# Attention with one projection per head pair, DMA for the swapped halves and the row maxima, and V products in two groups

## Chip, core, metric

The kernel runs on one core of one Trainium2 chip. The metric is the device time of one execution in microseconds, the median over runs. The program is one launch: a layer norm stage, an attention stage over 16 sequences with the routing of the feed-forward stage woven in, and the feed-forward stage itself.

## The reference

```
x (16, 512, 256);  xn = layernorm(x)
attention(xn):  h = layernorm(xn)*scale + bias
   c_q = h @ w_down_q.T ; c_kv = h @ w_down_kv.T          (latent width 128)
   q, k, v = up projections, 16 heads of 64
   q, k = rope(q), rope(k):  e' = e*cos - o*sin,  o' = e*sin + o*cos   (e, o: even and odd elements)
   out = softmax(q k^T / 8) v @ w_out.T + xn
ffn(xn):  8 experts, balanced assignment by top-k of scores, gelu MLP 256-1024-256
result = x + attention(xn) + ffn(xn)
```

## The kernel before

The attention stage runs over sequences `b` of 512 tokens and, within one, over 8 pairs of heads `p`; `g = 8 b + p` counts pairs. All five engines run the same nest (`each_pair`, `body`) and meet through semaphores; there is no planner, the order on each engine is that of its code. 14 sequences run in a hardware loop, two at a time, the last two are written out.

Three pairs are in flight. In `body` of pair `g` TensorE makes the scores and V products of `g`, the row maxima of `g + 1` and the projections of `g + 2`.

- `project` (L471): three float32r matmuls (high and low parts) of a 128-column weight slice with the latents into the one PSUM tile `xb`. It is called four times a pair: `qA`, `qB`, `kA`, `kB`, where B is the same projection with the even and odd weight columns swapped. `rotate` (L872, VectorE) multiplies A by `cos` and B by `sin`, `sum_q` and `sum_k` (L993, L1000, GpSimd) add the two.
- `rounded` and `rounded_k` (L653, L667, ScalarE): `qC` gets each head's rounded q in its own half of the partitions and, by a second cast (L662), in the other half as well; `kA` gets rounded k, `kB` a second copy of it (L670). `k_rest` and `q_rest` (L857, L864, and L988 on GpSimd) put what rounding lost into the other half of `kA` and into `qD`.
- `maxima` (L483): four times two matmuls of q with k into the one two-bank tile `mb`; `reduce` (L868, VectorE) takes the negated row maxima. `maxima_rows` (L499) transposes these to 8 rows, `row_maxima` (L881, VectorE) spreads them over 8 rows of `qD` with the mask `own`; against rows of ones in `kB` they are subtracted inside the score matmuls.
- `scores` (L503) into a ring of two tiles, `exps` (L673, ScalarE), `times_v` (L518) into the one bank `po`, `add_half` (L1007, GpSimd) adds probabilities in twos, `denominators` (L529) sums them by ones through `xb`, then `den_rows`, `reciprocals` and `normalise` (L888 to L906, VectorE) write `oT`. After the 8 pairs `out_pair` (L553) multiplies by `wo` into `mb`.
- Routing: VectorE runs one step a pair (`route_first`, `route_second`) in 13 of every 16 pairs; `total` (L538) sums counts over partitions through `xb`.

TensorE's order within a pair (L579 to L605) is S0 S1 M0 qA M1 S2 qB M2 S3 kA total M3 kB MR V0 V1 V2 D V3, with S scores, M maxima, MR `maxima_rows`, V `times_v`, D `denominators`. In pair 4 the next sequence's transposes (`transpose_z`), in pair 5 its `latents` follow MR. SP (L404) only moves the residual rows in and out and loads the next sequence.

## Time and profile before

| | us |
|---|---|
| median of 3 runs | 3391.04 |
| lowest and highest | 3381.88, 3404.98 |
| the profiled execution | 3401.81 |
| its span, first to last instruction | 3400.0 |
| TensorE, VectorE busy | 2886.4, 2308.9 |
| ScalarE, GpSimd busy | 1463.6, 1518.0 |
| granted TensorE clock, mean | 0.954 |

Busy time is that of an engine's instructions; the idle time before an instruction is put down to what released it. Most matmuls have 512 columns; a float32 product appears as two matmuls.

### The profile page before, as it was taken

What the parts mean: (1) busy time and instruction counts of PE and PEld (TensorE: products, weight loads), DVE (VectorE), ACT (ScalarE), POOL (GpSimd) and SP (SyncE); (2) the same over time, 40 slices, a digit from 0 to 9 for tenths busy, and PEclk for the clock granted to TensorE, in tenths of its full rate; (3) what the DMA queues carried; (4) which work ended last, traced back from release to release, by engine and by line L of the source; (5) the groups of instructions that cost most, each with busy time, mean ns of one, the idle gap of its engine ahead of it and who ended that gap; (6) DMA issues with size and microseconds to landing.
All of it is one profiled execution on the core that took longest, in us unless ns stands there. A gap on an engine that the chain in (4) does not pass through costs nothing. (4 is left out here: it accounts for less than half of the span.)

```text
span 3400.0 us, 40779 instructions
## 1 busy us (share of the span) xinstructions
PE 2886.4 (85%) x12466; PEld 1801.7 (53%) x12466; DVE 2308.9 (68%) x3526; ACT 1463.6 (43%) x1959; POOL 1518.0 (45%) x945
## 2 busy tenths in 40 slices
PE   4578888888888888888888888888888998598887
PEld 1244545454545454545454545454545454477777
DVE  4468686868686858685868586868686757265665
ACT  3445454535454545454535354545444544122322
POOL 2135353435353535343535343535343757444543
PEclk8789999999999999999999999999999999799999
DMA  6300000000000000000000000000000000323231
GB/s 229 136 1 7 13 7 14 7 13 7 14 7 13 7 14 7 13 7 14 7 13 7 14 7 13 7 14 7 13 7 13 7 13 1 96 83 108 82 109 38
DMA packets 77829, 100.81 MB, mean 30 GB/s; under 512 B 16689, under 2 KB 60593, under 8 KB 77361
## 3 DMA queue, kind: packets, MB, share of 16 engines
q1 hardware_dynamic: 67248, 72.97, 6.6%
q0 software_dynamic: 10368, 25.21, 2.3%
q8 instruction: 109, 1.79, 0.2%
q14 instruction: 104, 0.84, 0.1%
HBM read 64.57 MB, written 33.59 MB: 29 GB/s over the span
## 5 line engine op out<-in xcount | busy, mean ns | idle before, releaser
L1012 POOL TENSOR_TENSOR at_halves<-at_probs 128x1024 f32<-128x1024 f32 x256 | 608.4, 2377 | 546.6 <-ACT at_probs L678 393.6
L678 ACT ACTIVATE at_probs<-at_ring 128x1024 f32<-128x1024 f32 x512 | 511.8, 1023 | 645.1 <-PE at_ring L514 645.1
L870 DVE TENSOR_REDUCE at_mx<-at_maxima 128x2 f32<-128x1024 f32 x512 | 618.8, 1209 | 110.8 <-PE at_maxima L496 110.6
L524 PE MATMUL at_out<-at_probs,at_V 128*64 128x512 f32 x2048 | 507.3, 618 | 0.0
L496 PE MATMUL at_maxima<-at_kA,at_qC 128*128 128x512 f32 x1024 | 374.7, 448 | 155.8 <-DVE at_mx L870 127.8
L513 PE MATMUL at_ring<-at_qC,at_kA 128*128 128x512 f32 x1024 | 430.3, 420 | 0.8 <-ACT at_V L688 0.3
L514 PE MATMUL at_ring<-at_qD,at_kB 72*128 72x512 f32 x1024 | 414.1, 404 | 0.0
L991 POOL TENSOR_TENSOR at_qD<-at_qr,at_qC 64x512 fp32r<-64x512 f32 x128 | 184.6, 1442 | 461.6 <-ACT at_kA L665 461.4
L861 DVE TENSOR_TENSOR at_kA<-at_kr,at_kA 64x512 fp32r<-64x512 f32 x256 | 193.1, 754 | 245.4 <-ACT at_kA L665 227.2
L496 PEld LDWEIGHTS at_maxima<-at_kA,at_qC 128*128 128x128 f32 x1024 | 171.4, 198 | 294.4 <-DVE at_mx L870 165.3
L998 POOL TENSOR_TENSOR at_qr<-at_rot 128x512 f32<-128x512 f32 x128 | 164.2, 1283 | 285.7 <-DVE at_rot L878 285.7
L513 PEld LDWEIGHTS at_ring<-at_qC,at_kA 128*128 128x128 f32 x1024 | 201.0, 196 | 146.2 <-issue 96.8
L524 PEld LDWEIGHTS at_out<-at_probs,at_V 128*64 128x64 f32 x2048 | 139.8, 141 | 250.6 <-issue 233.5
L665 ACT CAST at_kA<-at_kr 64x512 fp32r<-64x512 f32 x256 | 157.9, 617 | 264.8 <-POOL at_kr L1005 262.8
L1253 PE MATMUL ff_ps_o<-ff_w,ff_hh 128*128 128x256 f32 x1536 | 210.3, 288 | 39.8 <-DVE ff_hh L1331 39.8
L534 PE MATMUL at_mixed<-at_halves,ones 128*64 128x512 f32 x1024 | 241.6, 592 | 0.0
L688 ACT COPY at_V<-at_ring 128x1024 f32<-128x1024 f32 x64 | 64.9, 1014 | 388.7 <-PE at_ring L438 388.7
L1253 PEld LDWEIGHTS ff_ps_o<-ff_w,ff_hh 128*128 128x128 f32 x1536 | 201.8, 192 | 55.8 <-DVE ff_hh L1331 48.0
L557 PE MATMUL at_maxima<-at_wo,at_oT 128*128 128x256 f32 x1024 | 225.3, 381 | 0.0
L514 PEld LDWEIGHTS at_ring<-at_qD,at_kB 72*128 72x128 f32 x1024 | 200.3, 196 | 41.1
L878 DVE TENSOR_TENSOR at_rot<-at_mixed,at_cos 128x512 f32<-128x512 f32 x256 | 177.0, 691 | 55.7 <-PE at_mixed L438 50.1
L557 PEld LDWEIGHTS at_maxima<-at_wo,at_oT 128*128 128x128 f32 x1024 | 193.2, 190 | 38.6 <-issue 13.0
(165 smaller groups left out, 4836.2 us busy)
## 6 DMA issues: line engine op xcount, KB each, us to landing
rows_scratch<-ln_zb SPq DMA_DIRECT2D x16, 1024.0 KB, 8.6
at_zr<-rows_scratch SPq DMA_DIRECT2D x32, 512.0 KB, 3.4
ff_raw<-in_w SPq DMA_DIRECT2D x16, 1024.0 KB, 8.2
ln_x<-in_x SPq DMA_DIRECT2D x16, 512.0 KB, 3.4
rows_scratch<-at_zr SPq DMA_DIRECT2D x16, 512.0 KB, 3.1
raw_wq<-in_wq SPq DMA_DIRECT2D x1, 1024.0 KB
raw_wk<-in_wk SPq DMA_DIRECT2D x1, 1024.0 KB
at_wo<-in_woT SPq DMA_DIRECT2D x1, 1024.0 KB
```

The source lines that it names most:

```text
L496: last = T.matmul(mb[:, i], qC[:, par, head, q * P:(q + 1) * P], kA[:, par, head], start=True, stop=True)
L513: T.matmul(slot[:, head], kA[:, par, head, keys], qC[:, par, head], start=True, stop=False)
L514: last = T.matmul(slot[:, head], kB[0:DH + MROWS, par, head, keys], qD[0:DH + MROWS, par, head], start=False, stop=True)
L524: last = T.matmul(po[head * DH:(head + 1) * DH], V[:, kt, h * DH:(h + 1) * DH], probs[:, p % 2, kt, head], start=(kt == 0), stop=(kt == TQ ...
L534: last = T.matmul(xb[head * DH:(head + 1) * DH], t["ones"][:, 0:DH], halves[:, half, head], start=(half == 0), stop=(half == 1))
L557: last = T.matmul(mb[:, q // 2, (q % 2) * D:(q % 2 + 1) * D], oT[:, p, q * P:(q + 1) * P], wo[:, p], start=(p == 0 and q % 2 == 0), stop=( ...
L678: A.activation(probs[:, p % 2, kt], ring[ring_local(b, "S", p, kt) % 2][:], ACT.Exp, scale=SCALE).then_inc(ring_read, 1)
L861: V_.tensor_tensor(kA[o, par, head], kr[s], kA[s, par, head].bitcast(F32), ALU.subtract).then_inc(alo_ready, 1)
L870: V_.tensor_reduce(mx[:, 2 * j:2 * j + 2], mb[:], AX.X, ALU.max, negate=True).then_inc(m_read, 1)
L991: G.tensor_tensor(qD[0:DH, p % 2, 0], qr[0:DH], qC[0:DH, p % 2, 0].bitcast(F32), ALU.subtract).then_inc(qlo_ready, 1)
L1012: G.tensor_tensor(halves[:, half], probs[:, p % 2, 2 * half], probs[:, p % 2, 2 * half + 1], ALU.add).then_inc(halves_added, 1)
L1253: last = T.matmul(acc(q), xx, ww, start=(f == 0 and m == 0 and q % 2 == 0), stop=(f == NF - 1 and m == 2), skip_group_check=True)
```

## The change

1. q and k are projected once each (`WHAT` has two entries, the swapped weight columns are gone, `wq` and `wk` are half as wide). `rotate` multiplies the one projection by `cos` and by `sin` in one instruction of 1024 elements (`turns`). SP then copies the sine product by DMA to the neighbouring partitions, two DMAs each (`cross`), and the sums read `rot` and `crossed`.
2. The second copies of q and k (`qC`'s other half, `kB`) are made by SP's DMAs (`stack`), two for each head, instead of ScalarE's casts.
3. The row maxima go from PSUM into `mrows` by a ScalarE copy (`maxima_copied`) and by one DMA (`spread_maxima`) into one row of `qD`; `row_maxima`, `own` and the 8 rows are gone, the second score matmul has 65 rows instead of 72.
4. TensorE's order is S0 S1 M0 q S2 M1 k V0 V1 M2 S3 total M3 MR V2 D V3.
5. SP runs this for every pair; its loads of the next sequence and of the residual move to pairs 0 and 5.

```diff
+            def cross(n, what, g):
+                w, done, summed = (0, q_crossed, qr_ready) if what == "q" else (1, k_crossed, kr_ready)
+                sp.wait_ge(x_read, n + 1)
...
+                    sp.wait_ge(summed, g)
...
+                sp.dma_start(crossed[0::2, w], rot[1::2, w, 1]).then_inc(done, 16)
+                sp.dma_start(crossed[1::2, w], rot[0::2, w, 1]).then_inc(done, 16)
+            def stack(g, p, head):
...
+                sp.wait_ge(hi_ready, 2 * g + head + 1)
...
+                sp.dma_start(qC[o, par, head].bitcast(F32), qC[s, par, head].bitcast(F32)).then_inc(q_stacked[head], 16)
+                sp.dma_start(kB[0:DH, par, head].bitcast(F32), kA[s, par, head].bitcast(F32)).then_inc(k_stacked[head], 16)
+            def spread_maxima(g, p):
+                sp.wait_ge(m_copied, g + 1)
...
+                sp.dma_start(qD[DH:DH + 1, p % 2].rearrange("o h (t n) -> o (h t) n", t=TQ).bitcast(F32),
+                             mrows[:].bitcast(F32)).then_inc(m_rows, 16)
...
+                for p in range(PAIRS):
+                    g = PAIRS * b + p
+                    if not last or p + 1 < PAIRS:
+                        for head in range(2):
+                            stack(g + 1, p + 1, head)
+                    if not last or p + 2 < PAIRS:
+                        for what in ("q", "k"):
+                            cross(x_at(xs, (what, p + 2)), what, g + 2)
+                    if not last or p + 1 < PAIRS:
+                        spread_maxima(g + 1, p + 1)
...
                 if j == 0 and p:
-                    pe.wait_ge(m_rows, g)
+                    pe.wait_ge(m_copied, g)
...
                 if j % 2 == 0:
                     pe.wait_ge(alo_ready, 2 * g + head + 1)
+                    pe.wait_ge(q_stacked[head], 16 * (g + 1))
...
                 if kt == 0:
-                    pe.wait_ge(m_rows, g + 1)
+                    pe.wait_ge(m_rows, 16 * (g + 1))
                     pe.wait_ge(qlo_ready, 2 * g + 2)
-                    pe.wait_ge(kb_ready, g + 1)
+                    for head in range(2):
+                        pe.wait_ge(k_stacked[head], 16 * (g + 1))
...
                     scores(b, g, p, 0)
                     scores(b, g, p, 1)
                     mxs(0)
-                    proj("qA")
+                    proj("q")
+                    scores(b, g, p, 2)
                     mxs(1)
-                    scores(b, g, p, 2)
-                    proj("qB")
+                    proj("k")
+                    times_v(b, g, p, 0)
+                    times_v(b, g, p, 1)
                     mxs(2)
                     scores(b, g, p, 3)
-                    proj("kA")
                     if ("total", p) in X[xs[1]]:
                         total(xs, i, p)
                     mxs(3)
-                    proj("kB")
...
-                    for kt in range(TQ - 1):
-                        times_v(b, g, p, kt)
+                    times_v(b, g, p, 2)
                     denominators(b, xs, g, p)
                     times_v(b, g, p, TQ - 1)
...
+            def maxima_copied(g):
+                act.wait_ge(mt_full, g + 1)
...
+                A.copy(mrows[:], mb[0:MROWS, 0, 0:P]).then_inc(m_copied, 1)
...
                 A.copy(qC[s, par, head], qr[s])
-                A.copy(qC[o, par, head], qr[s])
...
                     exps(b, g, p, 3)
+                    if nxt:
+                        maxima_copied(g + 1)
...
-                V_.tensor_tensor(rot[:, (0 if q else 2) + (what[1] == "B")], xb[:], (sin if what[1] == "B" else cos)[:],
+                V_.tensor_tensor(rot[:, 0 if what == "q" else 1], xb[:].unsqueeze(1).broadcast_to([P, 2, S]), turns[:],
                                  ALU.mult).then_inc(x_read, 1)
...
                     red(0)
-                    turn("qA")
+                    turn("q")
                     if p:
                         reciprocals(xs, g - 1, p - 1)
+                        normalise(b, last, g - 1, p - 1)
                     red(1)
-                    if p:
-                        normalise(b, last, g - 1, p - 1)
-                    turn("qB")
+                    turn("k")
                     red(2)
-                    turn("kA")
                     if ("total", p) in X[xs[1]]:
                         take_total(xs, p)
                     red(3)
-                    turn("kB")
-                    if nxt:
-                        row_maxima(g + 1, p + 1)
...
-            def sum_q(n, g):
-                pool.wait_ge(x_read, n + 1)
+            def sum_q(g):
+                pool.wait_ge(q_crossed, 32 * (g + 1))
```

## Rows read from the trace of the kernel before

**Rows 1.** The page, part 1: busy time, share of the span and instructions.

```profile
PE 2886.4 (85%) x12466; PEld 1801.7 (53%) x12466; DVE 2308.9 (68%) x3526; ACT 1463.6 (43%) x1959; POOL 1518.0 (45%) x945
```

**Rows 2.** Groups by line: shapes, count, busy us, mean ns, idle before.

```profile
L870 DVE TENSOR_REDUCE at_mx<-at_maxima 128x2 f32<-128x1024 f32 x512 | 618.8, 1209 | 110.8 <-PE at_maxima L496 110.6
L1012 POOL TENSOR_TENSOR at_halves<-at_probs 128x1024 f32<-128x1024 f32 x256 | 608.4, 2377 | 546.6 <-ACT at_probs L678 393.6 <-PE at_mixed L438 152.5
L678 ACT ACTIVATE at_probs<-at_ring 128x1024 f32<-128x1024 f32 x512 | 511.8, 1023 | 645.1 <-PE at_ring L514 645.1
...
L861 DVE TENSOR_TENSOR at_kA<-at_kr,at_kA 64x512 fp32r<-64x512 f32 x256 | 193.1, 754 | 245.4 <-ACT at_kA L665 227.2 <-DVE at_rt_cnt L765 13.4 <-DVE at_rt_cnt L787 1.6
...
L878 DVE TENSOR_TENSOR at_rot<-at_mixed,at_cos 128x512 f32<-128x512 f32 x256 | 177.0, 691 | 55.7 <-PE at_mixed L438 50.1
...
L1005 POOL TENSOR_TENSOR at_kr<-at_rot 128x512 f32<-128x512 f32 x128 | 162.8, 1272 | 92.8 <-DVE at_rot L878 92.8
...
L662 ACT CAST at_qC<-at_qr 64x512 fp32r<-64x512 f32 x256 | 158.1, 618 | 3.0
...
L884 DVE TENSOR_TENSOR at_qD<-at_maxima,at_own 8x1024 fp32r<-8x1024 f32 x128 | 155.7, 1216 | 4.9 <-PE at_maxima L501 0.9
```

**Rows 3.** Timeline, ordinary pair with routing: start, us, engine, line, [idle before].

```profile
1428.12 0.50 PE L513 MATMUL at_ring<-at_qC,at_kA 128*128 128x512 f32 x1
...
1430.77 1.22 DVE L870 TENSOR_REDUCE at_mx<-at_maxima 128x2 f32<-128x1024 f32 x1 [0.26 <-PE at_maxima L496]
...
1434.66 0.67 DVE L906 TENSOR_TENSOR at_oT<-at_out,at_rec 128x512 f32<-128x512 f32 x1
1434.87 0.72 PE L496 MATMUL at_maxima<-at_kA,at_qC 128*128 128x512 f32 x2 [0.45 <-DVE at_mx L870]
...
1440.36 0.27 PE L501 MATMUL at_maxima<-ident,at_mx 128*8 128x128 f32 x1 [0.62 <-DVE at_mx L870]
1440.56 2.79 PE L524 MATMUL at_out<-at_probs,at_V 128*64 128x512 f32 x12
...
1445.87 0.50 PE L513 MATMUL at_ring<-at_qC,at_kA 128*128 128x512 f32 x1
```

**Rows 4.** Timeline of VectorE: reciprocal transposes in pairs 4, 5, 6, 7.

```profile
1487.83 0.71 DVE L899 STREAM_TRANSPOSE at_rec<-at_rec_col 128x512 f32<-128x512 f32 x1
...
1507.11 0.71 DVE L899 STREAM_TRANSPOSE at_rec<-at_rec_col 128x512 f32<-128x512 f32 x1
...
1527.80 0.71 DVE L899 STREAM_TRANSPOSE at_rec<-at_rec_col 128x512 f32<-128x512 f32 x1
...
1544.35 0.71 DVE L899 STREAM_TRANSPOSE at_rec<-at_rec_col 128x512 f32<-128x512 f32 x1
```

**Rows 5.** Timeline, first pair of a sequence (pair 0), and a DMA issue.

```profile
1404.18 0.37 SPq L406 DMA_DIRECT2D at_zr<-rows_scratch  x1
...
1405.17 0.47 PE L513 MATMUL at_ring<-at_qC,at_kA 128*128 128x512 f32 x1
...
1407.50 0.62 ACT L665 CAST at_kA<-at_kr 64x512 fp32r<-64x512 f32 x1
...
1412.53 1.22 PE L496 MATMUL at_maxima<-at_kA,at_qC 128*128 128x512 f32 x2 [2.21 <-DVE at_mx L870]
```

**Rows 6.** Timeline, V products of another ordinary pair of that sequence.

```profile
1476.05 4.47 PE L524 MATMUL at_out<-at_probs,at_V 128*64 128x512 f32 x12
```

**Rows 7.** Windows there: stretch, length, busy by engine, granted clock, DMA.

```profile
1476.00:1480.50 4.50, 4.50 (x15) 1.43 (x16) 4.07 (x11) 2.66 (x5) 2.53 (x2) 0.62 0.00 0
```

**Rows 8.** DMA issues: count, KB each, median us from issue to landing.

```profile
at_zr<-rows_scratch SPq DMA_DIRECT2D x32, 512.0 KB, 3.4
...
ff_b<-in_b SPq DMA_DIRECT2D x8, 128.0 KB, 4.2
...
ident<-in_ident SPq DMA_DIRECT2D x1, 64.0 KB, 1.9
```

**Rows 9.** Timeline, transpose of the first maxima, ahead of the loop.

```profile
193.08 0.38 PE L501 MATMUL at_maxima<-ident,at_mx 128*8 128x128 f32 x1 [1.32 <-DVE at_mx L870]
```

141 lines of the change are left out of this document (74 added, 67 removed).

## The prediction

> **What bounds the kernel now.** I read the page first, then the groups by line, then the timeline of single head pairs. The page shows TensorE busy 85% and VectorE 68% [rows 1], which alone names no bound. 2,450 of the 3,400 us go into 16 sequences of 8 head pairs, so the unit is the pair, counted here from the first score matmul of one pair (S0) to that of the next. In an ordinary pair with routing work it takes 1445.87 - 1428.12 = 17.75 us [rows 3]. It has two halves. In the first, up to the transpose of the maxima (MR, at 12.24), VectorE and TensorE take turns: there is one tile of maxima and one `xb`, so a product waits for a reduction and a reduction for a product. The 36 big matmuls of this half would need some 8.5 us at 0.235 us apart (the eight of S0 and S1 and two of the maxima fill the 2.65 to reduction 0, the last one's 0.4 and a start of 0.1 included). In the second, from MR on, TensorE runs 24 matmuls with V and ones without a gap, 5.5 us. So the path is: S0, S1 (2.0 us), first maxima, the chain of VectorE to the fourth reduction, MR, then matmuls of V. A pair without routing takes 1544.35 - 1527.80 = 16.55 [rows 4]: routing itself lies beside the second half, but its `total`, between two users of `xb`, costs 1.2.
>
> **The change, part by part.** Times below count from S0 of an ordinary routed pair; durations are rows' [rows 2, 3].
>
> *Removed.* Six of twelve projection matmuls (1.4 us of TensorE, most in its gaps); four casts of 0.62 on ScalarE (2.5 us); the 1.22 us `row_maxima` on VectorE, which lies behind MR, beside V products. Two turns of 1024 elements replace four of 512. The trace has 1024 elements read from PSUM at 1.21 and 1.22 us (lines 870, 884), so I price a turn at 1.21; the other bound is the old pair of turns, 1.38.
>
> *VectorE's chain, new.* Reduction 0 starts at 2.65, as now. Reduction 0 1.21, turn q 1.25 with its gap, reciprocal and transpose 1.0, normalise 0.67: ends at 6.75. Reduction 1 to 7.9, turn k to 9.15. Meanwhile the first two V products (eight matmuls at 0.218, the spacing behind MR: 5.51 less 0.3 over 24; 1.85 with their start) overwrite `po` and so wait for normalise: 6.8 to 8.65. The third maxima stand behind them, data at 9.3; this costs only 0.15. Reduction 2 ends 10.5. The fourth maxima wait for it, 0.05 + 0.72 + 0.05, so reduction 3 runs 11.35 to 12.55, MR at 12.6. `total` is now beside reduction 2 and waits for nobody. So the first half grows by 0.4: a full-width turn q and k both stand ahead of reduction 3, where the fourth old turn stood behind it.
>
> *Second half.* 16 matmuls instead of 24, 3.5 + 0.25 us: S0 returns at 16.4. **Pair: 17.75 to 16.4 with routing (-1.35), 16.55 to 16.4 without (-0.15).**
>
> *The new path of q and k.* Nine DMA issues per pair on SP, which now has two in a whole sequence but for the store; at 0.37 each [rows 5] 3.3 us of 16.4. SP takes them in program order: behind a waiting `stack` stand both crossings, behind them the spread. At the end of a sequence its wait for the added output stands ahead of pair 1's stacks, but those need a round that comes seven us later. The fourth exp ends 11.3, GpSimd's second half sum (2.38) 13.7, `sum_k` (1.27) 15.0, ScalarE's round of head 0 15.65, of head 1 16.9. Then head 0's copy of q must land before the first maxima of the next pair, 16.4 + 2.0 = 18.4: issue at 15.75 leaves 2.65. Crossings: q issued 5.2 and 5.6, wanted by 10.0 (`sum_q` stands ahead of the second half sum on GpSimd); k 9.2 and 9.6, wanted by 13.7, so 4.1 or more is allowed. Spread: MR, its 0.27 and as much again to the reader, then ScalarE's copy of 8 rows (not in the trace; between 0 and a cast's 0.62, I take 0.3): 13.5, wanted at 16.4: 2.9 allowed. That copy waits on ScalarE for MR with the next rounds behind it; they need `sum_k` at 15.0 anyway. The new wait of the first maxima for the copy of q has projection q and the third scores behind it, so a late landing shifts the whole first half. VectorE's own chain to reduction 0 (round of head 1 at 16.9, rests of k and q 1.4, transpose 0.71) is ready 0.2 before the path's 19.05: nearly a second bound.
>
> *The price of a landing.* No row shows SBUF to SBUF. 64 KB landed in 1.9, 512 KB in 3.4, 128 KB, queued behind large loads, in 4.2 [rows 8]. By the straight line between the first two, 128 KB takes 2.1; I take 2.2, as two are issued together into an otherwise almost empty queue. Bounds 1.9 and 4.2. At 2.2 all is hidden, the copy of q by 0.45 us under the matmuls of the second half and the two first scores. Beyond 2.65 each us is a us per pair.
> The Trainium skill (DMA: Bandwidth & Descriptors, Anatomy of one DMA) gives about 2.0 us fixed plus bytes over 436 GB/s, fitted on another issue path; as an estimate from that page 128 KB takes 2.3, where the row of that size has 4.2. By the page the sum stands, by the row it becomes the slow rival below.
>
> *Pairs 4 and 5* hold the next sequence's transposes and latents; ScalarE does their evictions ahead of the rounds. Now 19.28 and 20.69 [rows 4]. New: the chain over ScalarE binds (transposes to 13.9; eviction and cast of 1024 elements, 2.5 with their starts by line 678's 1.02; four rounds 2.5; on VectorE the second rest of k, that of q and the transpose, 0.7 each; less the 2.65 of a frame): 18.3; latents likewise 19.9. Gains 1.0 and 0.8.
>
> *Pair 0*: 22.95 now, from 1405.17 [rows 5] to 1428.12. ScalarE must copy V first, so round 0 ends late; without one cast it ends 1407.50, head 0's copy lands 9.8, reduction 0 at S0 + 5.35. No normalise here, so MR at 14.45, S0 at 18.2. But TensorE fell to half clock in this stretch, after it had waited 2.21 (the two maxima took 1.22 there [rows 5], 0.72 elsewhere), and it will wait as long for the copy: 1.7 us more (a fall at the head of twelve V matmuls made 2.79 into 4.47 [rows 3, 6]). 19.95, gain 3.0; 4.7 if the clock holds.
>
> *Before the loop*: two rounds and two splits of the weights lose 1024 of 2048 elements each, at least half of the 1.2 us that 1024 cost elsewhere; I take 2 us. Four projections fewer, each three matmuls at twice 0.235 and a turn of 0.69 in series, 8.4 us, less a crossing and what a turn grows by, 3.4: MR at about 188 instead of 193.08 [rows 9], 5 us. The feed-forward stage is untouched.
>
> **The sum.** Seven pairs of sequences have routing: per two sequences 8 ordinary routed pairs. 56 x 1.35 = 76; 24 unrouted (14, and 10 in the last two sequences) x 0.15 = 4; pairs 4, 14 x 1.0 = 14; pairs 5, 14 x 0.8 = 11; pairs 0, 16 x 3.0 = 48; start 7. Total 160. The profiled execution took 3401.8, its span 3400.0, so 3242; the median of the runs, 3391.0, lies 0.3% under it: 3231.
>
> **Rivals.** *Landing in between, 3.3 us* (nearer to the 512 KB row). The first maxima wait to 15.75 + 3.3: pair 17.0. Routed gain 0.75 x 56 = 42, unrouted loss 0.45 x 24 = -11, pairs 4 and 5 about 0, pairs 0 2.3 x 16 = 37, start 4: 72, so 3319. For it: two DMAs at a time and half the partitions; against: the 64 KB row at 1.9.
>
> *The other side: the copy of q is the new bound, landing 4.2*, the row of its very size. Pair 17.9: routed -8 (loss 0.15 x 56), unrouted 1.35 x 24 = -32, pairs 4 and 5 about -1 each, -31, pairs 0 +27, start +3: 41 lost, 3432. It decides from about 3.9 us on. Against: that row's queue was full of 1 MB loads, here it is empty but for one 512 KB load in pairs 0 and 5.
>
> *The clock.* New idle of TensorE: 0.95 before the V products, 1.3 before MR. Of ordinary pairs some already lose the clock behind such gaps: 0.62 granted [rows 7] and 4.47 us for the twelve V matmuls [rows 6], 1.7 on that pair, about once in a sequence. If every pair did, 104 more x 1.68 = 175: 3406, no change; half of them 3319. Against: the gaps of now (0.45 and 0.62 [rows 3], several in a row) are filled by V products, and the stretches around the new ones are dense.
> The Trainium skill (TensorE: Matmul & The Clock Gate, What's actually happening) says the throttle is the default and activity releases it; six matmuls fewer speak for this rival. The rows only show that a fall follows thin stretches, and most ordinary pairs of now at full clock.
>
> *More comes out*: the clock holds in pairs 0 (27 us) and gaps close: 3190.
>
> **Chances.** Forecast 0.60 (3231, own range 3190 to 3280), landing in between or half the clock lost 0.18 (3319), more than forecast 0.08, clock in every pair 0.05 (3406), copy bound 0.09 (3432). The range runs from the case above to between 3319 and the next: 3180 to 3340, which leaves out the last two, 0.14, and some of the first. About 1% is what a measurement of this kernel can tell, 3357 to 3425: faster 0.82, same 0.07, slower 0.11.
>
> **What would show it.** Right: S0 to S0 at 16.4 in ordinary pairs, routed or not; MR near 12.6; V products starting right at normalise's end; crossings and stacks landing in 2.0 to 2.5; first maxima released by VectorE or TensorE's order, not by a DMA; turns of 1.2 us. Wrong: first maxima or S0 waiting for a DMA (landing rivals; the wait gives the landing time), 0.43 us between matmuls in most pairs (clock), turns near 1.4 or a GpSimd sum that waits for its crossing, or a wait of SP that holds up a stack.

## The result and the profile after

The changed kernel takes 3487.24 us (median of 4 runs, 3458.52 to 3497.92) against 3398.01 for the kernel before on the same chip: a ratio of 1.0255, 95% interval 1.0177 to 1.0333. It is slower, by 1.8 to 3.3%. The forecast of 3231 us and its range, 3180 to 3340, are both missed.

The profiled execution took 3480.45 us, its span 3478.7, mean granted clock 0.926 (before 0.954). The page, part 1, and its groups by line, then the part on DMA issues (count, KB each, us to landing); they answer to [rows 1, 2, 8]:

```profile
PE 2803.3 (81%) x11698; PEld 1703.5 (49%) x11698; DVE 2296.0 (66%) x3142; ACT 1169.0 (34%) x1575; POOL 1524.3 (44%) x945
...
L730 ACT ACTIVATE at_probs<-at_ring 128x1024 f32<-128x1024 f32 x512 | 513.1, 1025 | 1097.3 <-PE at_ring L568 1096.4
...
L923 DVE TENSOR_REDUCE at_mx<-at_maxima 128x2 f32<-128x1024 f32 x512 | 622.8, 1216 | 256.2 <-PE at_maxima L549 255.5
...
L914 DVE TENSOR_TENSOR at_kA<-at_kr,at_kA 64x512 fp32r<-64x512 f32 x256 | 251.4, 982 | 263.6 <-ACT at_kA L723 244.6
...
L930 DVE TENSOR_TENSOR at_rot<-at_mixed,at_turns 128x1024 f32<-128x1024 f32 x256 | 312.4, 1220 | 38.0 <-PE at_mixed L490 34.0
...
at_crossed<-at_rot SPq DMA_DIRECT2D x512, 128.0 KB, 2.0
at_qC<-at_qC SPq DMA_DIRECT2D x256, 128.0 KB, 2.2
at_kB<-at_kA SPq DMA_DIRECT2D x256, 128.0 KB, 2.4
```

Every engine works less or the same. One row stands out: the rest of k (line 914, 861 before) costs 982 ns on the mean instead of 754 [rows 2], with the same shape and the same data. The turn (1220) and the landings (2.0 to 2.4) are what the prediction took. The timeline of an ordinary routed pair, which answers to [rows 3]:

```profile
1988.50 0.50 PE L567 MATMUL at_ring<-at_qC,at_kA 128*128 128x512 f32 x1
...
1991.16 1.23 DVE L923 TENSOR_REDUCE at_mx<-at_maxima 128x2 f32<-128x1024 f32 x1 [1.30 <-PE at_maxima L549]
...
1994.58 0.69 DVE L951 TENSOR_TENSOR at_oT<-at_out,at_rec 128x512 f32<-128x512 f32 x1
...
1995.33 1.94 PE L578 MATMUL at_out<-at_probs,at_V 128*64 128x512 f32 x8 [0.67 <-DVE at_oT L951]
...
2001.30 0.27 PE L554 MATMUL at_maxima<-ident,at_mx 128*8 128x128 f32 x1 [1.32 <-DVE at_mx L923]
...
2005.09 0.50 PE L567 MATMUL at_ring<-at_qC,at_kA 128*128 128x512 f32 x1
```

Counted from S0: reduction 0 at 2.66, normalise to 6.77, V products to 8.77, MR at 12.80, the next S0 at 16.59. The prediction had 2.65, 6.75, 8.65, 12.6 and 16.4. This is the shortest kind; most ordinary routed pairs take 16.8 us, where the kernel before takes 17.7, so 0.9 to 1.15 of the forecast 1.35 us came. The loss is elsewhere, and the starts of all pairs, read from the timelines of both kernels, say where. Four stretches of the span:

| stretch | before | after | after less before |
|---|---|---|---|
| to the first S0 | 200.7 | 197.2 | -3.5 |
| 14 looped sequences | 2405.7 | 2427.8 | +22.1 |
| last two, to the last output stage | 293.1 | 351.7 | +58.7 |
| from there to the end | 500.6 | 502.0 | +1.4 |

And the mean S0 to S0 of each pair over the 14 looped sequences, in us (pair 7 with its output stage and the V stage):

| | p0 | p1 | p2 | p3 | p4 | p5 | p6 | p7 and output |
|---|---|---|---|---|---|---|---|---|
| before | 22.8 | 18.1 | 18.3 | 18.3 | 18.9 | 20.8 | 17.5 | 37.0 |
| after | 18.9 | 18.8 | 16.8 | 17.1 | 19.3 | 23.9 | 22.2 | 36.3 |

Pairs 0, 2, 3 and 7 bring 7.3 us per sequence; pairs 1, 4, 5 and 6 take 8.8 back, pairs 5 and 6 alone 7.8. Below, the first sequence of each two in the loop is called even, the second odd; their routing steps differ.

**In the loop: VectorE beside GpSimd.** Pair 5 of an even sequence, S0 at 1330.32 and 26.2 us long, in the timeline:

```profile
1329.60 2.39 POOL L1025 TENSOR_TENSOR at_hs<-at_h,at_hs 128x1024 fp32r<-128x1024 f32 x1 [1.78 <-ACT at_hs L695]
...
1330.59 3.62 DVE L914 TENSOR_TENSOR at_kA<-at_kr,at_kA 64x512 fp32r<-64x512 f32 x2 [1.44 <-ACT at_kA L723]
...
1333.84 2.58 POOL L1050 TENSOR_TENSOR at_halves<-at_probs 128x1024 f32<-128x1024 f32 x1 [0.17 <-ACT at_probs L730]
...
1334.14 2.82 DVE L919 TENSOR_TENSOR at_qD<-at_qr,at_qC 64x512 fp32r<-64x512 f32 x1
...
1336.89 0.70 DVE L938 STREAM_TRANSPOSE at_rec<-at_mixed 128x512 f32<-128x512 f32 x1
...
1337.65 0.79 PE L488 MATMUL at_mixed<-at_cl,at_wq 128*128 128x512 f32 x1 [4.00 <-DVE at_rec L938]
```

The two rests of k take 3.62 instead of 1.4, the rest of q 2.82 instead of 0.68. The latter starts 0.30 behind the start of GpSimd's half sum and ends 0.54 behind its end (1336.42), which is what one would see if it stood until GpSimd was done and then ran. `den_rows` is queued behind it, so `xb` comes free late, TensorE stands 4.00 us ahead of the projection of q, and the matmuls behind that run at the lower level of the clock (0.63 us each in the timeline, 0.40 elsewhere; granted 0.76 in the 7 us from 1338). The Trainium skill (SBUF — State Buffer, Who interferes with whom) says that a VectorE instruction with two SBUF inputs and a GpSimd instruction that reads SBUF exclude each other for the whole of the one that came first, and that `tensor_reduce` never takes part. The trace agrees: the 512 reductions (line 923) lie between 1.18 and 1.23 us, half sums beside them or not.

Over the 14 looped sequences the rests of k and q (224 and 112, means 1004 and 951 ns in the groups below) stand 102 us above their shortest times of 0.684 and 0.680; in the kernel before it is 17 us, and none of its rests of q is longer than 0.685. It holds for the smallest operations. The answer on line 815, a routing step of 128x7 elements that mostly meets GpSimd's `sum_k` (ns, min/median/max):

```profile
L815 DVE TENSOR_TENSOR at_rt_cand<-cand_bits,at_rt_cur x77: 157/1199/1279, 215.6 to 2503.7; 128x7 int32<-128x7 int32 x77
```

One input is no protection in itself: the routing's `tensor_scalar` on line 832 (128x64, one input tile) takes 1.23 us where it meets `sum_k`, that on line 834, of the same shape, 0.25.

**In the last two sequences: scatters beside crossings.** There GpSimd issues 64 indirect scatters of the routed order, 4 or 5 a pair. The timeline of one crossing of q, the last two rows of it those of the sum and of the next first maxima, then the DMA issues and the software queue of 2625 to 2976:

```profile
2671.29 0.59 SPq L420 DMA_DIRECT2D at_crossed<-at_rot  x1
...
2675.16 3.67 SPq L420 DMA_DIRECT2D at_crossed<-at_rot  x1
...
2680.00 1.26 POOL L1037 TENSOR_TENSOR at_qr<-at_rot,at_crossed 128x512 f32<-128x512 f32 x1 [11.10 <-DMA at_crossed<-at_rot]
...
2690.80 1.19 PE L549 MATMUL at_maxima<-at_kA,at_qC 128*128 128x512 f32 x2 [3.18 <-DMA at_qC<-at_qC]
```

```profile
q0 software_dynamic: 1888, 0.03, 0.4%
...
at_crossed<-at_rot SPq DMA_DIRECT2D x56, 128.0 KB, 4.2
at_qC<-at_qC SPq DMA_DIRECT2D x30, 128.0 KB, 4.6
...
order_scratch<-token_ids,at_rt_ge POOLq DMA_INDIRECT x60, 8.8
```

This crossing was issued by 2671.3 and is used at 2680.0, 8.7 us later instead of 2.0; the median landing is twice that of the loop, the longest 13.7 us (2.9 in the loop). It is not GpSimd that is late here: it stood idle 11.10 us ahead of this sum, and 95.2 us ahead of the 14 sums of q in this stretch, each time for the crossing. The kernel before issued the same scatters and had in its pairs no use of a DMA's result but the load of the next rows.

### The profile page after: what moved, and what is told of

Same layout as the page of the kernel before. It is cut to its first block and busy times, and to the rows that moved or that the text cites. A ratio compares the mean times of both kernels' runs of the same rounds, so it can differ in the third digit from the quotient of the medians.

```text
span 3478.7 us, 41492 instructions
## 1 busy us (share of the span) xinstructions
PE 2803.3 (81%) x11698; PEld 1703.5 (49%) x11698; DVE 2296.0 (66%) x3142; ACT 1169.0 (34%) x1575; POOL 1524.3 (44%) x945
## 3 DMA queue, kind: packets, MB, share of 16 engines
q1 hardware_dynamic: 151200, 206.73, 20.2%
## 5 line engine op out<-in xcount | busy, mean ns | idle before, releaser
L1050 POOL TENSOR_TENSOR at_halves<-at_probs 128x1024 f32<-128x1024 f32 x256 | 620.6, 2424 | 535.7 <-ACT at_probs L730 438.7
L578 PE MATMUL at_out<-at_probs,at_V 128*64 128x512 f32 x2048 | 543.5, 631 | 50.4 <-DVE at_oT L951 50.4
L549 PE MATMUL at_maxima<-at_kA,at_qC 128*128 128x512 f32 x1024 | 375.5, 450 | 123.0 <-DMA at_qC<-at_qC 45.9
L914 DVE TENSOR_TENSOR at_kA<-at_kr,at_kA 64x512 fp32r<-64x512 f32 x256 | 251.4, 982 | 263.6 <-ACT at_kA L723 244.6
L568 PE MATMUL at_ring<-at_qD,at_kB 65*128 65x512 f32 x1024 | 423.8, 414 | 0.0
L1037 POOL TENSOR_TENSOR at_qr<-at_rot,at_crossed 128x512 f32<-128x512 f32 x128 | 164.0, 1281 | 500.5 <-DMA at_crossed<-at_rot 500.5
L930 DVE TENSOR_TENSOR at_rot<-at_mixed,at_turns 128x1024 f32<-128x1024 f32 x256 | 312.4, 1220 | 38.0 <-PE at_mixed L490 34.0
L588 PE MATMUL at_mixed<-at_halves,ones 128*64 128x512 f32 x1024 | 276.3, 662 | 19.9 <-POOL at_halves L1050 19.7
L578 PEld LDWEIGHTS at_out<-at_probs,at_V 128*64 128x64 f32 x2048 | 126.6, 139 | 277.6 <-issue 171.3
L568 PEld LDWEIGHTS at_ring<-at_qD,at_kB 65*128 65x128 f32 x1024 | 204.5, 200 | 42.3
L1367 DVE CAST ff_hh<-ff_h 128x512 fp32r<-128x512 f32 x128 | 115.1, 899 | 133.7 <-ACT ff_h L1337 133.7
```

Source lines behind the costliest of these rows:

```text
L549: last = T.matmul(mb[:, i], qC[:, par, head, q * P:(q + 1) * P], kA[:, par, head], start=True, stop=True)
L568: last = T.matmul(slot[:, head], kB[0:DH + 1, par, head, keys], qD[0:DH + 1, par, head], start=False, stop=True)
L578: last = T.matmul(po[head * DH:(head + 1) * DH], V[:, kt, h * DH:(h + 1) * DH], probs[:, p % 2, kt, head], start=(kt == 0), stop=(kt == TQ ...
L588: last = T.matmul(xb[head * DH:(head + 1) * DH], t["ones"][:, 0:DH], halves[:, half, head], start=(half == 0), stop=(half == 1))
L914: V_.tensor_tensor(kA[o, par, head], kr[s], kA[s, par, head].bitcast(F32), ALU.subtract).then_inc(alo_ready, 1)
L930: V_.tensor_tensor(rot[:, 0 if what == "q" else 1], xb[:].unsqueeze(1).broadcast_to([P, 2, S]), turns[:], ALU.mult).then_inc(x_read, 1)
```

## The experiments

Each ran on the chip beside the kernel before; ratios are to that with the 95% interval. A pair's length is S0 to S0, a mean over the loop if not said otherwise. Two theories, one for each half of the loss: GpSimd stands in VectorE's way (loop), scatters delay the crossings (last two). The rival to both was that the late pairs are late for their own work and for the clock. The four runs of the changed kernel lie between 3458.5 and 3497.9 us, so 10 to 25 us more or less than its median is within their spread; such a difference is called open below.

### e1: keep the first half sum off the rests

```diff
 def add_half(b, xs, g, p, half, nxt):
+    if half == 0 and nxt:
+        pool.wait_ge(qlo_ready, 2 * g + 4)
```

> The changed kernel with one wait more: GpSimd starts the first half sum of a pair only when VectorE has done its rest of q for the next pair (q_rest). Theory (GpSimd beside VectorE): VectorE's operations between two SBUF tiles stretch while GpSimd works, 0.68 to 2.8 us for q_rest beside a half sum, and that starves the projection of q behind den_rows. Then q_rest is 0.7 us in every pair, the second pair of an even sequence falls from 20.5 to 17 us, the pairs that start late lose 1 to 3 us each, and the time is 3370 to 3430 us. Rival (DMA): the rests stretch because the stacking transfers, which are new, move through the same tiles; then q_rest keeps its 2.8 us in those pairs, the half sums only come later, and the time is 3487 us or 10 to 30 us more.

3431.6 us (1.0103, 1.0058 to 1.0147), 56 below the changed kernel. The groups by line of VectorE in 200 to 2600, first of the changed kernel, then of this one:

```profile
L914 DVE TENSOR_TENSOR at_kA<-at_kr,at_kA 64x512 fp32r<-64x512 f32 x224 | 225.0, 1004 | 169.3 <-ACT at_kA L723 150.4 <-DVE at_rt_cnt L818 13.5 <-DVE at_rt_cnt L840 1.6
L919 DVE TENSOR_TENSOR at_qD<-at_qr,at_qC 64x512 fp32r<-64x512 f32 x112 | 106.5, 951 | 0.0
```

```profile
L914 DVE TENSOR_TENSOR at_kA<-at_kr,at_kA 64x512 fp32r<-64x512 f32 x225 | 226.3, 1006 | 159.5 <-ACT at_kA L723 140.7 <-DVE at_rt_cnt L818 13.4 <-DVE at_rt_cnt L840 1.6
L919 DVE TENSOR_TENSOR at_qD<-at_qr,at_qC 64x512 fp32r<-64x512 f32 x113 | 77.1, 682 | 0.0
```

The rest of q, which the wait protects, is at 682 ns everywhere; the rests of k, which it doesn't, are unchanged. The stacking transfers are still there, so the DMA rival is out. Pair 6 fell from 22.2 to 19.9, pair 5 only to 23.1. Pair 1 fell from 18.8 to 17.0, but pair 0 rose from 18.9 to 20.9, so the two together take the same 37.8. In the profiled executions the loop has 35 us of the gain (2427.8 to 2393.1), about what the rests of q lost in length (30 us).

### e2 and e3: the low parts on VectorE, and both edits

```diff
 ...
-                    if p == 4 and not last:
-                        rest(hs[:, 1], h32[:], hs[:, 0], hhi_ready, b + 2, hlo_ready)     # GpSimd; cl's likewise
+                    if p == 4 and not last:                                               # VectorE, behind route_second
+                        low_part(hs[:, 1], hs[:, 0], hhi_ready, b + 2, hlo_ready)
```

> The changed kernel with the two low parts of a sequence (hs and cl, 128x1024, 2.4 us each on GpSimd, behind pair 4 and pair 5) computed by VectorE behind its work of that pair instead. Theory (GpSimd beside VectorE): the two rests of k in pair 5 (3.62 us for two beside GpSimd's 2.39 us) come back to 1.4, GpSimd's q_rest and half sum come 2.4 us earlier, and pairs 5 and 6 fall from about 26.8 and 20.7 us (even) and 22 and 24 (odd) to 20 to 21 and 18 to 19, which is 90 to 140 us over the sequences: 3350 to 3400 us. Rival (the late pairs are late for their transposes, their latents and the granted clock, and the low parts ride along): VectorE only takes on 2 x 1.1 us per sequence, time 3487 to 3520 us.

> The changed kernel with both edits: the first half sum of a pair waits for VectorE's rests, and VectorE computes the low parts. Theory (GpSimd beside VectorE): the excess of pairs 1, 4, 5 and 6 over the ordinary ones is mostly gone, 10 to 14 us per sequence for 14 sequences, 140 to 200 us: 3290 to 3350 us, below the kernel before (3398). Rival (other causes): 3470 to 3530 us.

3474.8 us (1.0237, 1.0194 to 1.0279) and 3437.3 (1.0115, 1.0071 to 1.0159): 12 below the changed kernel (open), and 6 above e1. A miss. VectorE now does 1.23 us of low part between ScalarE's cast and the routing step, and in the even pair 5 the rests start 3.2 us behind S0 instead of 0.3. In e2 they then meet the half sum there; in e3, which has the wait, all three are back at 0.68 to 0.69 us, and the pair still takes 25.7 to 25.9. So it is not the length of the rests that counts but when the last of them ends. VectorE has no room for the work; moving it there trades one delay for another.

### e4: all scatters behind the last pair

```diff
-                    if last_two:
-                        k = PAIRS * odd + p
-                        scatter_order(...)
             each_pair(pool, body)
+            scatter_order(range(NT))
```

> The changed kernel with the 64 indirect scatters of the order, which stand 4 or 5 to a pair in the last two sequences, all issued behind the last pair on GpSimd. Theory (scatters beside crossings): the transfers that cross q and stack q share the DMA engines with the scatters, land after 8.7 and 5.3 us instead of 2.0 and 2.2, and cost the last two sequences 59 us against before. With the scatters gone from the pairs their landings are 2.0 to 2.4 us and their pairs 16.6 to 17 us as in the loop (the last two sequences shorter by 50 to 60 us up to the last pair), while 64 scatters of 1.26 us each, 81 us, stand in the open behind it: 3500 to 3525 us in all. Rival (GpSimd's issuing itself is late, its queue and not the DMA engines): the landings keep their 5 to 9 us, or the sums were late for GpSimd; then the pairs still get shorter, but the crossings were at most 2.5 us where no scatter preceded them.

3510.95 us (1.0335, 1.0292 to 1.0378), 24 above the changed kernel, the expected size though open by the spread. The DMA issues of its last two sequences (2640 to 2930):

```profile
at_crossed<-at_rot SPq DMA_DIRECT2D x56, 128.0 KB, 2.0
at_qC<-at_qC SPq DMA_DIRECT2D x28, 128.0 KB, 2.2
at_kB<-at_kA SPq DMA_DIRECT2D x28, 128.0 KB, 2.4
```

Without scatters the landings are those of the loop. The last two sequences take 309.5 us instead of 351.7 (before 293.1). So 42 of the 59 us are the scatters, with the time that GpSimd needs to issue them (about 1.0 us each, ahead of its rest of q), which no run separates from what they do to the transfers. Of the 16 that remain, 11 are in the even pairs 5 and 6, which collide as in the loop (26.2 and 20.6 us, before 19.6 and 16.6). The 64 scatters in the open add 73 us at the end.

### e5, e6, e7: VectorE's queue rearranged

e5 gives both rests of q to GpSimd. e6 moves `den_rows` to the front of VectorE's pair:

```diff
+                    if p:
+                        den_rows(xs, g - 1, p - 1)
                     route_first(i, xs, last_two, PAIRS * odd + p)
                     if nxt:
                         k_rest(g + 1, p + 1, 0)
```

e5's edit is below; e7 has both and `route_first` behind `turn("q")`.

```diff
-                        q_rest(g + 1, p + 1)                         # VectorE, in the loop
 def q_rest(g, p, both):                                              # GpSimd
     ...
+        pool.wait_ge(hi_ready, 2 * g + 2)
+        G.tensor_tensor(qD[0:DH, p % 2, 1], qr[DH:P], qC[DH:P, p % 2, 1].bitcast(F32), ALU.subtract).then_inc(qlo_ready, 1)
```

> The changed kernel with the rest of q of both heads on GpSimd (in the loop; in the last two sequences VectorE keeps its head), each waiting for the one before it, ahead of the half sums. Theory (VectorE is the second bound, and what GpSimd stretches counts whole): VectorE loses 0.68 us per pair, 2.8 where a half sum lay beside it, and the projection of q, which waits for den_rows behind it, starts that much sooner: pair 1 back at 17, pairs 4 to 6 1 to 3 us shorter, 3390 to 3430 us, at least as much as the wait of the run before it gave (3432). Rival (the half sums, now 1.3 us later, hold the denominators): pairs of 17 to 18 everywhere, 3490 to 3560 us.

> The changed kernel with VectorE's den_rows of the pair before moved from behind the rests of k and q to the front of its pair, ahead of the routing step. It frees the bank in which the projection of q is built. Theory (the order on VectorE starves TensorE): in the late pairs TensorE stands 3.3 to 4.0 us ahead of the projection of q for den_rows; that wait goes, the clock stays, and pairs 1 and 4 to 6 lose 1 to 4 us each, 60 to 110 us over 14 sequences: 3375 to 3430 us. Rival (the reduction of the first maxima, also behind the rests, ends last, so TensorE waits as long at the next place): each pair within 0.7 us of before, 3475 to 3500 us.

> The changed kernel with three edits: both rests of q on GpSimd in the loop, den_rows first on VectorE, and the first routing step of a pair (1.2 + 0.6 + 0.6 us ahead of the rests of k) moved behind the turn of q. Theory (VectorE's chain from the last reduction of a pair to the first of the next is what TensorE waits for, and the clock falls behind it): that chain loses 3.1 us and the wait for den_rows goes; the late pairs come to their own length, 16.6 plus 1.1 for the transposes, 16.6 plus 5 for the latents, 17 to 18 for pair 6: 3290 to 3370 us. Rival (the late pairs are late by ScalarE's normalisation and TensorE's own work): 3440 us or more.

3464.0 (1.0192, 1.0155 to 1.0229), 3680.4 (1.0811, 1.0767 to 1.0855) and 3677.3 (1.0814, 1.0776 to 1.0852). e5 takes 23 us off (open), less than e1, a miss: pair 1 falls to 17.3 and pair 5 to 21.6, but pair 4 rises from 19.3 to 21.2. e6 and e7 are wrong by 250 us and more, and e6 shows why in its timeline (S0 at 1287.40):

```profile
1269.06 2.92 POOL L1050 TENSOR_TENSOR at_halves<-at_probs 128x1024 f32<-128x1024 f32 x1 [1.38 <-ACT at_probs L730]
...
1269.77 2.77 DVE L914 TENSOR_TENSOR at_kA<-at_kr,at_kA 64x512 fp32r<-64x512 f32 x1
...
1286.66 0.72 DVE L938 STREAM_TRANSPOSE at_rec<-at_mixed 128x512 f32<-128x512 f32 x1 [3.10 <-PE at_mixed L588]
...
1287.41 1.75 DVE L914 TENSOR_TENSOR at_kA<-at_kr,at_kA 64x512 fp32r<-64x512 f32 x2
```

The denominators are nearly TensorE's last matmuls of a pair, so `den_rows` at the front waits 3.10 us for them with the rests of k behind it. These slip into the half sum, where one alone takes 2.77, and the next pair loses again: pair 2 takes 22.8 us on the mean, 24.0 at worst. Of these orders, rests first is the best.

### e8 and e11: the two V groups, undone and alone

```diff
                     proj("k")
-                    times_v(b, g, p, 0)
-                    times_v(b, g, p, 1)
                     mxs(2)
 ...
-                    times_v(b, g, p, 2)
+                    for kt in range(TQ - 1):
+                        times_v(b, g, p, kt)
```

That is e8, on the changed kernel. e11 does the reverse to the kernel before, behind `proj("qB")`.

> The changed kernel with the first group of the products with V (key tiles 0 and 1, 1.94 us in each pair) moved back from amid the maxima to the end of the pair, on TensorE alone. By the prediction's sum the two groups fill TensorE's waits for the maxima; undone, an ordinary pair goes from 16.6 to about 17.7 to 18.5 us, which is 110 to 200 us: 3560 to 3680 us. Theory (VectorE's tail, the stretch from a pair's last reduction to its next rests, is what broke): the 1.94 us at the end of the pair give VectorE its slack back, ordinary pairs go to 17.7 to 18 but the late ones stop losing 3 to 7 us: 3430 to 3530 us.

> The kernel before with one part of the change alone: the products of key tiles 0 and 1 with V (1.94 us) moved from the end of a pair to behind the second projection of q, amid the maxima. By the prediction's working the group fills waits for the reductions: the pair goes from 17.75 to 16.5 to 17.2 us, 3280 to 3350 us. Rival (the tail of a pair is where VectorE makes its maxima row, its routing step and its rests, and loses its cover): the rests of k and with them the next pair's maxima are late, pairs of 18 to 20, 3420 to 3600 us.

| | V in one group | V in two |
|---|---|---|
| projections and maxima as before | 3400 (before) | 3630.5 (e11), 1.0675, 1.0649 to 1.0702 |
| single projections, DMA | 3654.3 (e8), 1.0754, 1.0713 to 1.0796 | 3487.2 (changed) |

Each half of the change alone costs 6.8 to 7.5%, together 2.6%. e8's time is as expected, though its ordinary pair is not (17.7 to 18.5 expected); e11 lies outside both of its forecasts. The timeline of e8, then that of e11:

```profile
1353.05 0.50 PE L567 MATMUL at_ring<-at_qC,at_kA 128*128 128x512 f32 x1
...
1361.19 0.70 PE L549 MATMUL at_maxima<-at_kA,at_qC 128*128 128x512 f32 x2 [1.98 <-DVE at_mx L922]
...
1366.11 4.75 PE L578 MATMUL at_out<-at_probs,at_V 128*64 128x512 f32 x12
...
1373.36 0.50 PE L567 MATMUL at_ring<-at_qC,at_kA 128*128 128x512 f32 x1
```

```profile
996.10 0.50 PE L513 MATMUL at_ring<-at_qC,at_kA 128*128 128x512 f32 x1
...
1004.71 1.94 PE L524 MATMUL at_out<-at_probs,at_V 128*64 128x512 f32 x8 [0.98 <-DVE at_oT L907]
...
1007.35 1.22 DVE L871 TENSOR_REDUCE at_mx<-at_maxima 128x2 f32<-128x1024 f32 x1 [2.10 <-PE at_maxima L496]
...
1012.08 0.27 PE L501 MATMUL at_maxima<-ident,at_mx 128*8 128x128 f32 x1 [0.61 <-DVE at_mx L871]
...
1015.87 0.50 PE L513 MATMUL at_ring<-at_qC,at_kA 128*128 128x512 f32 x1
```

In e8 MR stands at 12.76, as in the changed kernel: the group cost nothing there, because it fills a wait (1.98 us ahead of the third maxima). Without it TensorE stands, the clock falls (granted 0.83 over this pair), and the 12 V matmuls take 4.75 us instead of 2.79 [rows 3]: 20.31 us, and in 3.7 more than 16.6 the clock has as large a part as the 1.94 us of the group. In e11 MR moves from 12.24 to 15.98: with four turns in VectorE's queue the group waits 0.98 for normalise and the third maxima behind it, so VectorE idles 2.10. The prediction priced the two halves together, which for the ordinary pair holds within 0.4 us; they are not two gains that can be had apart.

### e9: hs's parts off pair 5's rests

With e1's wait:

```diff
-                A.copy(hs[:, 0], h32[:]).then_inc(hhi_ready, 1)      # ScalarE, in normed
 ...
-                    if p == 4 and not last:                          # GpSimd
-                        rest(hs[:, 1], h32[:], hs[:, 0], hhi_ready, b + 2, hlo_ready)
 ...
                     exps(b, g, p, 1)
+                    if p == 5 and not last:
+                        hs_cast(b + 1, ring_at(b, "z"))
 ...
                     add_half(b, xs, g, p, 0, nxt)                    # GpSimd
+                    if p == 5 and not last:
+                        rest(hs[:, 1], h32[:], hs[:, 0], hhi_ready, b + 2, hlo_ready)
```

> The changed kernel with the wait of the first half sum for VectorE's rests, and with the high part of hs (ScalarE, 1.05 us) and its low part (GpSimd, 2.39 us) moved from ahead of pair 5's rounding to behind its second exponential and its first half sum. Theory (VectorE beside GpSimd in pair 5): the two rests of k there, 3.62 us beside hs's low part, come back to 1.4 and start 1 us sooner, the projection of q no longer waits 1.8 us for den_rows and the clock does not fall behind it: pair 5 from 22 to 25 us to 20.5 to 22, 14 times 1.5 to 3 us, 3385 to 3410 us against 3432 with the wait alone. Rival (pair 5 is late for the latents and for VectorE's routing step): pair 5 within 0.7 us of before, 3425 to 3445 us.

3402.6 us (1.0014, 0.9994 to 1.0034), 85 below the changed kernel. Pair 5 fell from 23.1 in e1 to 20.4, and that is before's 20.8 again. The loop takes 2358.9 us, 34 less than in e1.

### e10: fewer scatters per pair

```diff
+                        at = [0] + [2 * n for n in range(15)] + [46]
+                        scatter_order(range(at[k], at[k + 1] if k < 15 else NT))
```

> The same with the 64 scatters dealt out differently: two per pair instead of four or five from the second pair of the last two sequences on, 18 in the last pair but one and 18 in the last, which cross nothing. Theory (scatters beside transfers on the DMA engines): the landings of the crossings in those pairs fall from 8.7 to 4 to 6 us, the last two sequences lose 20 to 40 us of their 59 over before, of which up to 20 come back as scatters in the open at the end: 5 to 30 us below the run without it. Rival (one scatter ahead of a crossing delays it as much as five): within 8 us of it, or above.

3421.9 us (1.0067, 1.0043 to 1.009), 19 above e9. Half right: from their first S0 to the last output stage the last two sequences took 20.6 us less (323.2 against 343.8), as expected. But 36 scatters in two pairs without crossings kept GpSimd 45 us, mostly in the open.

### e12: the wait of e1 in the kernel before

```diff
+    if half == 0 and nxt:
+        pool.wait_ge(qlo_ready, 2 * g + 4)
```

> The kernel before with the wait of the first half sum for VectorE's rest of q. A control of the first run of this set, where the same wait took 56 us from the changed kernel. Theory (GpSimd and VectorE collide only where the changed kernel's rests come late): no change, within 0.5%, 3380 to 3410 us. Rival (both kernels carry the same collisions, and the change only inherited them): 30 to 60 us less here too, 3330 to 3370 us.

3390.4 us (0.9988, 0.9964 to 1.0011): no change. The kernel before has nothing for this wait to remove: its 128 rests of q take 0.679 to 0.685 us as they are. The run shows that the wait is free there, not that a collision would be.

### e13 and e14: one GpSimd addition beside the rests

```diff
                     if nxt:
                         q_rest(g + 1, p + 1)
+                    if p in (2, 3):
+                        pool.wait_ge(x_full, x_at(xs, ("den", p - 1)) + 1)
+                        G.tensor_tensor(halves[:, 0], turns[:], turns[:], ALU.add).then_inc(extra, 1)
+                        pool.wait_ge(extra, extra_at(b, p))
```

> The changed kernel with one GpSimd operation more in pairs 2 and 3 of each sequence, which are ordinary ones of 16.6 to 17 us: an addition of two constant tiles, 128x1024, 2.35 us, behind its rest of q and ahead of the first half sum (whose tile it writes, to be overwritten), so that it runs beside VectorE's rests of k and q. It takes no data from anybody. Theory (GpSimd beside VectorE's operations between SBUF tiles is the cause by itself): the rests, 1.7 and 0.68 us there now, take 3.5 to 4.5 together, the projection of q waits for den_rows behind them, the clock falls in some, and pairs 2 and 3 go to 19 to 24 us: 32 pairs by 2.5 to 7, 3570 to 3700 us. Rival (the half sums are only 1 us later and VectorE is not touched): rests unchanged, pairs within 0.5 us, 3485 to 3505 us.

> The kernel before with the same GpSimd addition in pairs 2 and 3 of each sequence. Theory (in the kernel before 5.5 us of products and denominators lie between the transpose of the maxima and the next scores, so its rests end well ahead of need): the rests stretch where the addition meets them, but the pairs lose under 1 us each, 3395 to 3430 us. Rival (it is as tight as the changed one): pairs 2 and 3 lose 2 us or more, 3460 us or more.

3575.7 us (1.052, 1.05 to 1.0541) and 3427.5 (1.0082, 1.0063 to 1.0101). One addition whose result nobody uses costs the changed kernel 88 us, 2.8 for each of 32, and the kernel before 28, 0.9 each. The timeline of e13, pair 2, S0 at 957.29 (line numbers are 4 higher than in the changed kernel from the projections on):

```profile
957.36 3.54 DVE L918 TENSOR_TENSOR at_kA<-at_kr,at_kA 64x512 fp32r<-64x512 f32 x2 [0.24 <-DVE at_rt_cnt L822]
...
957.73 1.89 POOL L1076 TENSOR_TENSOR at_halves<-at_turns 128x1024 f32<-128x1024 f32 x1
...
960.58 2.52 POOL L1054 TENSOR_TENSOR at_halves<-at_probs 128x1024 f32<-128x1024 f32 x1 [0.95 <-ACT at_probs L734]
...
960.81 2.83 DVE L923 TENSOR_TENSOR at_qD<-at_qr,at_qC 64x512 fp32r<-64x512 f32 x1
...
963.57 0.70 DVE L942 STREAM_TRANSPOSE at_rec<-at_mixed 128x512 f32<-128x512 f32 x1
...
964.32 0.79 PE L492 MATMUL at_mixed<-at_cl,at_wq 128*128 128x512 f32 x1 [3.29 <-DVE at_rec L942]
```

(e14 adds `cos` to itself in the same place.) This is pair 5's picture made by hand in a pair that was ordinary. First collision (3.54 for two rests), which pushes the rest of q into the real half sum (2.83), which costs TensorE 3.29 and then the clock: 23.9 us instead of 16.8. The same addition in pair 2 of the sequence before, S0 at 776.74:

```profile
775.11 3.38 DVE L918 TENSOR_TENSOR at_kA<-at_kr,at_kA 64x512 fp32r<-64x512 f32 x2 [0.24 <-DVE at_rt_cnt L822]
...
776.74 0.50 PE L571 MATMUL at_ring<-at_qC,at_kA 128*128 128x512 f32 x1
...
778.41 0.68 DVE L923 TENSOR_TENSOR at_qD<-at_qr,at_qC 64x512 fp32r<-64x512 f32 x1
```

The two rests of k are stretched as much (3.38), but they start 1.63 us ahead of S0, so the rest of q ends 2.35 behind it, ahead of the half sum at 3.28, and the pair takes 16.8 us: nothing is lost. In the loop 14 of the 28 pairs are of this kind (16.8 to 17.5 us), the other 14 take 20.2 to 24.0, and in 13 of these the rest of q starts behind the half sum and takes 2.83. So that GpSimd beside the rests can cost 7 us is shown, and also when: when it brings the rest of q behind the start of the half sum. In e14 the rests of all 28 looped pairs meet the addition, the rest of q starts at 2.38 at the latest and none meets the half sum (at 3.28 there too); the pairs lose 0 to 1 us. So in this test the two kernels differ in how late the rests come, not in the collision itself.

### e15 to e17: towards a kernel below both

e15 is e9 with cl's two parts moved (first below) and with TensorE's third scores ahead of the projection of q in pair 6; e16 adds the wait, e17 the last two lines.

```diff
+                    if p == 6 and not last:                          # ScalarE, behind rounded
+                        cl_cast(ring_at(b, "c"), x_at(xs, ("k", PAIRS - 1)) + 1)
+                    if p == 6 and not last:                          # GpSimd, behind q_rest
+                        pool.wait_ge(qlo_ready, 2 * g + 4)           # e16, e17
+                        rest(cl[:, 1], h32[:], cl[:, 0], chi_ready, b + 2, clo_ready)
+                        at = (0, 0, 2, 4, 6, 8, 10, 12, 28, 31, 34, 37, 40, 43, 46, 54, NT)   # e17
+                        scatter_order(range(at[k], at[k + 1]))
```

> The kernel of the ninth run (wait for the rests, hs's parts behind the exponentials of pair 5), and cl's high part on ScalarE now behind the rounding of pair 6 with its low part on GpSimd behind its rest of q there, so both are off VectorE's rests of k; TensorE takes the scores of key tile 2 ahead of the projection of q in that pair alone, since cl comes later. Theory (pair 6 was the same collision): pair 6 from 20.6 to 21.2 us to 17.5 to 19 us, 14 times 2 to 3 us, 3355 to 3380 us, which is below the kernel before. Rival (pair 6 then waits for cl instead): pair 6 at 20 us or above, 3395 to 3420 us.

> The kernel of e15 with one wait more: GpSimd starts cl's low part in pair 6 only when VectorE's rests of k and q for the next pair are done. Theory (the same collision once more, in the odd sequences, where the routing step makes the rests of k late): pair 6 of an odd sequence from 20.7 us to 17.7 to 19 us, 7 times 2 to 3 us, the even ones unchanged, 3370 to 3385 us. Rival (the low part is then late for the projection of q): pair 6 stays at 20 us or above in the odd ones and gets longer than 17.7 in the even ones, 3390 to 3405 us.

> The same, with the 64 scatters put where fewest transfers of the pairs run: 16 in the last pair of the last but one sequence, ahead of its output stage, 8 and 10 in the last two pairs of the last sequence, and 2 or 3 instead of 4 or 5 in each other pair. Theory (scatters beside crossings): the last two sequences, 58.7 us above the kernel before in the changed kernel and 50 in e15, lose 20 to 35 us of that, less 5 to 10 for scatters in the open at the end: 10 to 25 us below the run without it, 3350 to 3370 us, below the kernel before by 1%. Rival (any scatter ahead of a crossing costs the same): within 5 us of the run without it.

3391.7 us (0.9983, 0.9966 to 1.0), 3401.3 (1.0022, 1.0 to 1.0044) and 3394.3 (1.0003, 0.9979 to 1.0028). e15's even pair 6 fell from 20.4 in e9 to 18.3, the odd one only from 21.1 to 20.7; the total lies 11 us below e9, less than expected, and the two intervals overlap. Its 14 looped sequences take 2352.8 us, 53 less than before's 2405.7: the change does win in the loop once the collisions are thinned (2356.8 to 2365.6 in e9, e16 and e17). The last two still take 50 more. e16's rival held: odd pair 6 stayed at 21.0. In them the rests are clean (1.40 and 0.68 in the timeline), but the projection of q starts only when cl's low part ends, 0.1 us behind it: the collision is traded for a late cl. In e17 the last two sequences shortened to 333.4 from 347.4 in e16, with a lesson in the timeline of the pair behind the 16 scatters, the last of them issued at 2728.73:

```profile
2733.14 0.52 SPq L433 DMA_DIRECT2D at_qC<-at_qC  x1
...
2748.27 1.19 PE L549 MATMUL at_maxima<-at_kA,at_qC 128*128 128x512 f32 x2 [15.12 <-DMA at_qC<-at_qC]
```

A 128 KB transfer issued 3.4 us behind the last scatter lands 15 us later, and its pair takes 34.5 us. Crowding the scatters only gathers the same delay in one place. No version clearly below the kernel before was found.

## Why the prediction was wrong

**Right.** The unit and its two halves. TensorE's and VectorE's first half in an ordinary pair (12.6 for MR, measured 12.8; 16.4 for the pair, 16.6 to 16.8). The turn at 1.21 (1.22). The landing of 2.2 (2.0, 2.2, 2.4), against the 4.2 of [rows 8]; TensorE waited 45.9 us for the copy of q in the whole run, by the page's group of the maxima, 21 of it in the last two sequences and most of the rest in pair 0, where the prediction had such a wait. ScalarE's copy at 0.3 (0.26 in the timeline). Pair 0 with the clock held: 18.2 was named, most are 18.5. That no more than a few us come at the start (3.5 of 7). An issue on SP cost mostly 0.46 to 0.60, 0.70 for the spread, not 0.37; in the loop no consequence was seen.

**The step that failed in the loop** is the sentence "on VectorE the second rest of k, that of q and the transpose, 0.7 each", used for pairs 4 and 5 and for the "ready 0.2 before the path" of all. The rows gave 754 ns as a mean, which already held some collisions beside GpSimd, and I took 0.7 as the cost of an operation wherever it comes to lie. It is 0.7 alone, up to 2.8 beside GpSimd. The chain also left out VectorE's routing steps, which stand ahead of the rests in its queue, and pairs 1 and 6 were priced as ordinary ones. In an ordinary pair the slack was in fact larger than named: by the chain's own terms (16.9 + 1.4 + 0.71 against 19.05) it is 0.04 and not 0.2, measured it is the 1.30 us that VectorE stood idle ahead of reduction 0. That fits the ordinary pairs, which held.

In the sum: 145 us were forecast for the loop and 22 lost, a miss of 167, of which pair 6 has 76, pair 5 has 55, pair 1 has 29 and pair 4 has 18, while pair 0 gave 11 back. Keeping GpSimd off the rests recovered 69 of it in the loop (2427.8 to 2358.9 in e9), e15 75. The other 92 are still there in e15, mostly in pairs 6, 1 and 4, and here the rival holds at least in part: in the odd pair 4 the rests start 1.8 us behind S0, each at its own 0.69, because the routing's list step (lines 832 to 840) stands ahead of them on VectorE, and the pair takes 20.9 us on the mean against the 18.3 forecast. No run removes that lateness alone (e7 moves the routing step, but `den_rows` too), so what the 92 us consist of stays open.

**Why the kernel before did not show it.** It has collisions too (its 128x448 comparison of the routing takes 1311 ns on the mean in the groups of that kernel, 624 at the least), though hardly on the rests. And there 5.5 us lie between MR and the next S0; the change makes it 3.8, as intended, and moves VectorE's tail (1.0 us of it blocked beside `sum_k`, by the row of line 815) and the rests towards the path, onto it in the late pairs. The prediction counted the shorter second half as gain and not as cover lost. e14 against e13 shows what the cover is worth for one added operation: 0.9 against 2.8 us on the mean, the latter 7 or nothing, as its rests of q do or don't slip into the half sum.

**The step that failed in the last two sequences** is "an otherwise almost empty queue". It looked for large loads and found one of 512 KB; it did not count GpSimd's 64 scatters because they move 0.03 MB. Forecast 8 us gained there, measured 59 lost: a miss of 66. Of these e4 shows 42 to be scatters.

**The clock** was weighed as a rival for ordinary pairs, where it held, and not as an amplifier. The falls read here stood behind stretches in which TensorE waited for VectorE or a DMA, and one made 2.8 us of V products into 4.75 (e8). How long a wait it takes did not come out: in the changed kernel 2.27 us in one pair 0 (S0 at 1932.50) left the granted clock at 1.00, while 0.60 and 1.15 us in the pair behind it were followed by 0.66 over 5 us. 167, 66 and about 5 for start and end make the 238 us between 3242 and the profiled 3480.

## What to carry to other kernels

When an edit shortens the covered half of a loop, list what hid under it, and price that work at its worst observed time, not at its mean; min, median and max of the line tell whether it has company. Ask then when the last operation of that chain ends and what it would meet if it came a microsecond later. In these traces an operation of VectorE with two inputs in SBUF cost its own time plus the rest of whatever GpSimd operation it met, so give the two engines turns (one semaphore wait on GpSimd brought 56 us, and cost the kernel before nothing). Before moving an exchange between partitions to DMA, look for any indirect DMA in the same stretch, however few bytes it moves.
